# Two-layer expert kernel: layer 0 of the first two rows in native fp32, routing by one max and one index over rows on partitions

### What does this kernel compute?

```python
def layer0(x, cond, W_up, b_up, W_gate, b_gate, W_down, b_down):   # H = 256
    e = argmax(cond, axis=-1)
    up   = einsum('bsd,bhd->bsh', x, W_up[e])   + b_up[e][:, None, :]
    gate = einsum('bsd,bhd->bsh', x, W_gate[e]) + b_gate[e][:, None, :]
    return einsum('bsh,bdh->bsd', silu(up) * gate, W_down[e]) + b_down[e][:, None, :]

def layer1(x, cond, gate, up, down, sh_gate, sh_up, sh_down):      # I = 512
    w, sel = top_k(softmax(cond), 2);  w = w / w.sum(-1, keepdims=True)
    # dense_w[b, e] = w where e is one of sel[b], else 0
    out = sum_e dense_w[:, e] * (gelu(x @ gate[e]) * (x @ up[e])) @ down[e]
    return out + (gelu(x @ sh_gate) * (x @ sh_up)) @ sh_down

x = x + layer0(x, cond_8, ...)
x = x + layer1(x, cond_8, ...)
```

### Which lines change?

Routing: the conditions are also loaded as 8 rows on 8 partitions, and one max and one max_index on them give all indices; SyncE waits once for these. The broadcast conditions serve only the mixing weights. Rows 0 and 1 of layer 0 multiply raw fp32 weights by raw fp32 x, with no hi and lo parts of weights, x or hidden values. There are four raw w0 buffers instead of two, one pair of split buffers instead of two, and the biases are read from the raw buffer. x is still loaded as rows 0 to 2 and then rows 3 to 7, but is rounded row by row from row 2 on. 22 instead of 12 products of zeros stand ahead of layer 0, 3 instead of 5 ahead of layer 1. GpSimd waits for row 0's x1_lo before it splits expert weights.

```diff
 STEPS = MLPS * C1 // HALF
 H_RING = 3
+W0_RING = 4
 PS_RING = 2
 LAG = 2
 AHEAD = 2
...
-EARLY_X = AHEAD + 1
-assert B - 1 - EARLY_X == STEPS - 2
+EARLY_X = AHEAD
+FIRST_X = 3
+WARM = 22
...
-        w0_raw = [sb(f"w0_raw{j}", [P, W0]) for j in range(2)]
-        w0_hi = [sb(f"w0_hi{j}", [P, W0], F32R) for j in range(2)]
-        w0_lo = [sb(f"w0_lo{j}", [P, W0], F32R) for j in range(2)]
-        bias0 = [sb(f"bias0_{j}", [P, DOWN0 - BIAS0]) for j in range(2)]
-        half_bup0 = [sb(f"half_bup0_{j}", [P, C0]) for j in range(2)]
+        w0_raw = [sb(f"w0_raw{j}", [P, W0]) for j in range(W0_RING)]
+        w0_hi = sb("w0_hi", [P, W0], F32R)
+        w0_lo = sb("w0_lo", [P, W0], F32R)
+        half_bup0 = sb("half_bup0", [P, C0])
...
+        def raw0(b):
+            return w0_raw[b % W0_RING]
+
+        def bias0(b, c):
+
+            return raw0(b)[:, BIAS0 + c:BIAS0 + c + 1]
...
+            sp.dma_start(route_sb[:, :], cond.rearrange("(b e) -> b e", e=E)).then_inc(route_loaded, 16)
             sp.dma_start(cond_sb[:, :, :].rearrange("p b e -> p (b e)"),
                          cond.partition_broadcast(P)).then_inc(cond_loaded, 16)
...
             def load0(b):
 
-                sp.wait_ge(routed, b + 1)
-
-                if b >= 2 * AHEAD:
-                    sp.wait_ge(w0_lo_done, 2 * (b - 2 * AHEAD + 1))
-                elif b >= AHEAD:
-                    sp.wait_ge(up_gate0_lo_first, b - AHEAD + 1)
-                    sp.wait_ge(down0_lo_first, b - AHEAD + 1)
+                sp.wait_ge(routed, 1)
+                if b >= W0_RING:
+                    sp.wait_ge(x1_done, b - W0_RING + 1)
+                expert = sp.value_load(top_i[b:b + 1, 0:1], min_val=0, max_val=E - 1)
+                raw, w = raw0(b), w0_packed[bass.ds(expert, 1), :, :].rearrange("e p n -> (e p) n")
                 if b >= AHEAD:
-                    sp.wait_ge(bias0_ready, 2 * (b - AHEAD + 1))
-                expert = sp.value_load(top_i[0:1, b * E:b * E + 1], min_val=0, max_val=E - 1)
-                raw, w = w0_raw[b % 2], w0_packed[bass.ds(expert, 1), :, :].rearrange("e p n -> (e p) n")
-                if b >= AHEAD:
-                    sp.dma_start(raw[:, :], w).then_inc(w0_loaded[b % 2], 16)
+                    sp.dma_start(raw[:, :], w).then_inc(w0_loaded[b % W0_RING], 16)
                     return None
...
-                sp.wait_ge(routed, b + 1)
+                sp.wait_ge(routed, 1)
...
-                expert = sp.value_load(top_i[0:1, b * E + k - 1:b * E + k], min_val=0, max_val=E - 1)
+                expert = sp.value_load(top_i[b:b + 1, k - 1:k], min_val=0, max_val=E - 1)
                 sp.dma_start(w1_raw[k][b % 2][:, :],
                              w1_packed[bass.ds(expert, 1), :, :].rearrange("e p n -> (e p) n")
                              ).then_inc(w1_loaded[k][b % 2], 16)
...
-            sp.dma_start(x[:, EARLY_X * S:B * S], x_t[:, EARLY_X * S:B * S]).then_inc(x_loaded[1], 16)
+            sp.dma_start(x[:, FIRST_X * S:B * S], x_t[:, FIRST_X * S:B * S]).then_inc(x_loaded[1], 16)
...
             rest_shared(0)
-            rest_down0_first(0)
-            rest_down0_first(1)
             rest_shared(1)
+            rest_x(EARLY_X)
+            pool.wait_ge(x1_lo_done, 1)
             rest_w1(1, 0, 1, 0)
-            rest_w0(0, AHEAD + 1, 0)
+            rest_w0(AHEAD, 0)
             rest_w1(2, 0, 2, 0)
...
-            act.dma_start(x[:, 0:EARLY_X * S], x_t[:, 0:EARLY_X * S]).then_inc(x_loaded[0], 16)
-            act.wait_ge(x_loaded[0], 16)
-            nc.scalar.copy(x_hi[:, 0:EARLY_X * S], x[:, 0:EARLY_X * S]).then_inc(x_hi_done, 1)
-            act.wait_ge(top_d_done, 1)
-            nc.scalar.activation(top_e[:, :, :], top_d[:, :, :], ACT.Exp).then_inc(top_e_done, 1)
-
-            act.wait_ge(zeroed, 1)
-            nc.scalar.activation(table_out[:, 0:1], table_in[:, :], ACT.Silu)
+            act.dma_start(x[:, 0:FIRST_X * S], x_t[:, 0:FIRST_X * S]).then_inc(x_loaded[0], 16)
 
             def round_x(b):
                 if b == EARLY_X:
                     act.wait_ge(x_loaded[1], 16)
                 nc.scalar.copy(row(x_hi, b), row(x, b)).then_inc(x_hi_done, 1)
...
-            for n in range(2):
-                round_shared(n)
-            for b in range(AHEAD):
-                round_w0(b, b % 2, 1)
+            round_shared(0)
+            act.wait_ge(top_d_done, 1)
+            nc.scalar.activation(top_e[:, :, :], top_d[:, :, :], ACT.Exp).then_inc(top_e_done, 1)
+            nc.scalar.activation(table_out[:, 0:1], table_in[:, :], ACT.Silu)
+            round_shared(1)
             silu(0)
-            round_h0_first(0)
             silu(1)
+            nc.scalar.activation(table_out[:, 1:2], table_in[:, :], ACT.Gelu_apprx_tanh)
+            round_x(EARLY_X)
             round_w1(0, 0, 1, 0, first=True)
-            nc.scalar.activation(table_out[:, 1:2], table_in[:, :], ACT.Gelu_apprx_tanh)
             gelu(0, 0)
...
-            dve.wait_ge(cond_loaded, 16)
+            dve.wait_ge(route_loaded, 16)
+            nc.vector.max(route_v[:, :], route_sb[:, :]).then_inc(route_v_done, 1)
+            dve.wait_ge(route_v_done, 1)
+            nc.vector.max_index(top_i[:, :], route_v[:, :], route_sb[:, :]).then_inc(routed, 1)
...
-            for b in range(B):
-                step(nc.vector.max(top_v[:, b, :], cond_sb[:, b, :]))
-                nc.vector.max_index(top_i[:, b * E:(b + 1) * E], top_v[:, b, :], cond_sb[:, b, :]).then_inc(routed, 1)
-
+            dve.wait_ge(cond_loaded, 16)
+            for b in range(B - 1):
+                nc.vector.max(top_v[:, b, :], cond_sb[:, b, :])
+            step(nc.vector.max(top_v[:, B - 1, :], cond_sb[:, B - 1, :]))
             nc.vector.tensor_tensor(top_d[:, :, :], top_v[:, :, :], top_v[:, :, 0:1].to_broadcast([P, B, E]),
                                     ALU.subtract).then_inc(top_d_done, 1)
-
-
-            dve.wait_ge(x_hi_done, 1)
-            nc.vector.tensor_tensor(x_lo[:, 0:EARLY_X * S], x[:, 0:EARLY_X * S], x_hi[:, 0:EARLY_X * S].bitcast(F32),
-                                    ALU.subtract).then_inc(x_lo_first, 1)
...
-            def split_up_gate0(b):
-
-                lo, hi = W0_PIECES[0]
-                dve.wait_ge(w0_loaded[b], 16)
-                nc.vector.tensor_copy(w0_hi[b][:, lo:hi], w0_raw[b][:, lo:hi]).then_inc(up_gate0_hi_first, 1)
-                dve.wait_ge(up_gate0_hi_first, b + 1)
-                nc.vector.tensor_tensor(w0_lo[b][:, lo:hi], w0_raw[b][:, lo:hi],
-                                        w0_hi[b][:, lo:hi].bitcast(F32), ALU.subtract
-                                        ).then_inc(up_gate0_lo_first, 1)
-
-            def copy_bias(b, odd):
-
-                j = slot0(b)
-                dve.wait_ge(w0_loaded[odd], loaded(b, odd))
-                nc.vector.tensor_copy(bias0[j][:, :], w0_raw[odd][:, BIAS0:DOWN0]).then_inc(bias0_ready, 1)
-                nc.vector.tensor_scalar(half_bup0[j][:, :], w0_raw[odd][:, BIAS0:BIAS0 + C0], 0.5, None,
+            def halve_bias(b):
+
+                dve.wait_ge(w0_loaded[b % W0_RING], b // W0_RING * 16 + 16)
+                nc.vector.tensor_scalar(half_bup0[:, :], raw0(b)[:, BIAS0:BIAS0 + C0], 0.5, None,
                                         ALU.mult).then_inc(bias0_ready, 1)
...
             softmax_sum()
-            split_up_gate0(0)
-            copy_bias(0, 0)
-            split_up_gate0(1)
+            probabilities()
             product0(0)
-            copy_bias(1, 1)
-            rest_h0_first(0)
             residual0(0)
             round_x1(0)
             rest_x1(0)
             product0(1)
-            probabilities()
             product(0, 0, 0)
-            rest_h0_first(1)
             layer1(0, 0, first=True)
             for b in range(1, B):
                 layer1(b, b % 2, residual=b < B - 1, with0=b + AHEAD < B, last=b == B - 1)
 
...
+            def up0_first(b):
+
+                pe.wait_ge(w0_loaded[b], 16)
                 for bank, at, ready in zip(banks0(b), (UP0, GATE0), (up0_ready, gate0_ready)):
                     for c in range(C0):
                         cols = slice(at + c * P, at + (c + 1) * P)
-                        last = product3(chunk(bank, c), w0_hi[j][:, cols], w0_lo[j][:, cols],
+                        last = nc.tensor.matmul(chunk(bank, c), raw0(b)[:, cols], row(x, b), start=True, stop=True)
+                    last.then_inc(ready, 1)
+
+            def down0_first(b):
+
+                pe.wait_ge(down0_loaded[b], 16)
+                for c in range(C0):
+                    pe.wait_ge(h0_done, b * C0 + c + 1)
+                    cols = slice(DOWN0 + c * D, DOWN0 + (c + 1) * D)
+                    last = nc.tensor.matmul(out0_ps[:, 0:S], raw0(b)[:, cols], chunk(h0[slot0(b)], c),
+                                            start=c == 0, stop=c == C0 - 1)
+                last.then_inc(out0_ready, 1)
+
...
                     if first and s == 0:
```

(177 more changed lines are left out.)

### Where does the old version spend its time?

One profiled execution on the slowest core, in us unless ns is written; L12 is line 12 of the kernel. 1 busy time (PEld: TensorE's weight loads), 2 busy tenths in 40 slices (PEclk: granted clock), 3 DMA queues, 4 the chain that ended last, 5 costly groups with the idle time before them and its releaser, 6 DMA issues.

```text
span 144.9 us, 2587 instructions
## 1 busy us (share of the span) xinstructions
PE 135.1 (93%) x929; PEld 127.3 (88%) x929; DVE 85.8 (59%) x182; ACT 69.1 (48%) x119; POOL 59.1 (41%) x41
## 2 busy tenths in 40 slices
PE   5838769999999999999999999999999999999992
PEld 4537569999999999999999999999999999999991
DVE  1599886966944766358564674476535855325231
ACT  3276835478334751465426733466246521742310
POOL 0019423849912663239320960276524800570000
PEclk9986977999999999999999999999999999999999
DMA  2488799100654055602680076206520376001001
GB/s 85 180 230 286 234 390 374 47 0 0 217 173 160 2 187 152 243 3 29 243 297 15 0 253 241 90 0 210 173 94 0 64 209 233 5 0 36 0 0 36
DMA packets 5771, 18.82 MB, mean 130 GB/s; under 512 B 768, under 2 KB 2048, under 8 KB 5760
## 3 DMA queue, kind: packets, MB, share of 16 engines
q1 hardware_dynamic: 5616, 18.27, 37.1%
q10 hardware_dynamic: 144, 0.39, 0.7%
HBM read 17.62 MB, written 1.05 MB: 129 GB/s over the span
## 4 chain that ended last, share of the span: by engine, by line
PE 85%; DVE 7%; DMA 5%; issue 1%; SPq 0%
PE out_ps L753 29%; PE gate_ps L647 9%; PE gate_ps L651 9%; PE gate_ps L648 9%; PE up_ps L648 9%; PE up_ps L647 9%; PE up_ps L651 9%; DMA cond_sb<-cond 3%; DMA w_raw<-w 2%; DVE x_lo L569 2%; PE out_ps L651 2%; PE out_ps L648 1%; PE out_ps L647 1%; DVE w_hi L505 1%; DVE top_i L471 1%
## 5 line engine op out<-in xcount | busy, mean ns | idle before, releaser
L404 ACT ACTIVATE gelu_h<-gate_ps 128x512 f32<-128x512 f32 (+1 forms) x49 | 28.9, 591 | 53.3 <-PE gate_ps L651 53.2
L297 POOL TENSOR_TENSOR w_lo<-w_raw,w_hi 128x1024 fp32r<-128x1024 f32 x16 | 38.2, 2389 | 31.9 <-ACT w_hi L365 31.2
L753 PE MATMUL out_ps<-h,w_raw 128*128 128x256 f32 x192 | 48.8, 378 | 0.0
L580 DVE SCALAR_TENSOR_TENSOR h<-gelu_h,mix,up_ps 128x512 f32<-128x512 f32 (+1 forms) x33 | 24.0, 731 | 29.6 <-PE up_ps L651 28.0
L647 PE MATMUL gate_ps<-x_hi,w_hi 128*128 128x256 f32 x110 | 37.7, 342 | 0.5 <-DVE w_lo L507 0.5
L753 PEld LDWEIGHTS out_ps<-h,w_raw 128*128 128x128 f32 x192 | 32.8, 188 | 2.7
L647 PE MATMUL up_ps<-x_hi,w_hi 128*128 128x256 f32 x110 | 32.2, 292 | 0.0
L648 PE MATMUL gate_ps<-x_hi,w_lo 128*128 128x256 f32 x110 | 31.2, 284 | 0.0
L651 PE MATMUL gate_ps<-x_lo,w_hi 128*128 128x256 f32 x110 | 31.1, 283 | 0.0
L648 PE MATMUL up_ps<-x_hi,w_lo 128*128 128x256 f32 x110 | 31.0, 282 | 0.0
L651 PE MATMUL up_ps<-x_lo,w_hi 128*128 128x256 f32 x110 | 31.0, 281 | 0.0
(11 more groups left out here) (78 smaller groups left out, 123.8 us busy)
## 6 DMA issues: line engine op xcount, KB each, us to landing
w_raw<-w SPq DMA_DIRECT2D x16, 768.0 KB, 4.4
w_raw<-w SPq DMA_DIRECT2D x6, 386.5 KB, 4.4
out_t<-x SPq DMA_DIRECT2D x8, 128.0 KB, 4.4
w_raw<-shared SPq DMA_DIRECT2D x3, 256.0 KB, 4.6
x<-x_t SPq DMA_DIRECT2D x1, 640.0 KB, 7.3
w_raw<-w SPq DMA_DIRECT2D x2, 258.5 KB, 2.9
x<-x_t ACTq DMA_DIRECT2D x1, 384.0 KB, 4.3
w_raw<-w SPq DMA_DIRECT2D x2, 128.0 KB, 2.9
```

The costliest lines, as they stand in the source:

```text
L297: nc.gpsimd.tensor_tensor(w1_lo[k][:, lo:hi], w1_raw[k][odd][:, lo:hi], w1_hi[k][:, lo:hi].bitcast(F32), ALU.subtract).then_inc(w1_split[k ...
L404: nc.scalar.activation(gelu_h[s % H_RING][:, cols], gate1_ps[s % PS_RING][:, cols], ACT.Gelu_apprx_tanh).then_inc(gelu_done, 1)
L580: ins = nc.vector.scalar_tensor_tensor(h[r][:, cols], gelu_h[r][:, cols], mix[:, bass.ds(b * TOP_K + k - 1, 1)], up, ALU.mult, ALU.mult)
L753: last = nc.tensor.matmul(out1_ps[:, 0:S], raw[:, lo:lo + D], chunk(h[r], c), start=s == 0 and c == 0, stop=s == STEPS - 1 and c == HALF - 1)
```

### How long did it take before?

| what | value |
|---|---|
| time, median of 3 runs | 145.37 us (145.23 to 145.41) |
| profiled execution | 146.72 us, span 144.9 us, mean granted clock 0.976 |
| busy | PE 135.1 us (93%), PEld 127.3, DVE 85.8, ACT 69.1, POOL 59.1 |
| chain that ended last | PE 85%, DVE 7%, DMA 5% |
| native fp32 products (L753), two of them on the chain of waits | 0.86 us |
| a pass of fp32r, from start to start at full clock | about 0.117 us |
| second x load, 640 KB, issue to landing | 7.3 us |
| rounding one expert's gate and up weights on ScalarE (L365) | 1.04 us |

### What happened to the run time?

Change in run time: +2.9%.

| | before | changed |
|---|---|---|
| median | 145.4 us | 149.63 us (148.97 to 150.34) |
| ratio | 1 | 1.0288, 95% interval 1.0261 to 1.0315 |
| profiled execution, span | 146.72 us, 144.9 us | 148.89 us, 147.1 us |

The change makes the kernel 4.2 us slower. One thing about the first trace of before matters for what follows: its execution took 146.72 us, 1.3 us above the median. A second trace of it is among the experiments.

The account below looks back on a forecast made before the run. The prediction took the chain up to the third layer-1 product group's start as the bound, with gap-free TensorE work after it. It summed -2.2 + 1.5 + 0.2 = -0.5 us and predicted 144.8 us, range 142.4 to 146.8.

Parts of the forecast that it names:

- Routing and native fp32 bring the start of layer 1 forward, which alone is worth 3 to 5 us: Ahead of layer 1: weight load issued near 4.5 us, no later splits, no x1_lo wait; layer 1 3 to 5 us earlier.
- The third product group starts 2.2 us earlier than before, at 21.2 us: Row 0's layer 1: second x load lands about 17.2 us, then rounding and splits; start near 21.2 us instead of 23.43.
- Half-speed clock costs 1.5 us, half of an estimated 3 us: TensorE after idling some 4 us before the third product group: an estimated 3 us at 1.2 GHz costs 1.5 us.
- The native down product adds 0.2 us: After the third product group's start: the native fp32 down product was forecast to add 0.2 us.
- All that follows is gap-free TensorE work, so the end moves with that start: After the third product group starts: TensorE works without gaps, so the kernel's end moves with that start.
- The strongest other side: x near 18.5 us, the clock low for longer, 146.6 us: Strongest way to a slower end: x lands near 18.5 us, clock low for longer, 146.6 us; chance of slower 0.35.

### Why was the prediction wrong?

The main cause of the slowdown is one wait. In the changed kernel ScalarE rounds row 2 of x ahead of expert 1's weights, and this rounding waits for the second x load, which does not even hold row 2. ScalarE stood still for 4.35 us and GpSimd split the weights late. TensorE idled 4.93 us ahead of the third product group of layer 1, the first that reads these weights, and then ran at 1.2 GHz. With only that wait moved to row 3 the kernel took 142.45 us instead of 149.63, less than the 145.4 of before.

The prediction named this wait, but its sum of gain and wait came to -0.5 us, or 144.9 us, written as 144.8; the measured change was +4.2 us. Step by step:

- *Routing and native fp32 bring the start of layer 1 forward, which alone is worth 3 to 5 us.* Right in the main. The first weight load is issued at 3.52 us (before: 6.24; estimated: 4.5), and layer 0's first product is at 8.92 us (before: 9.63; estimated: near 9). Row 0's layer 1 starts 2.65 us earlier than in the first trace of before (14.31 and 16.96 us), somewhat less than forecast. But with the wait moved and the tensors at before's addresses the whole kernel took 141.40 us, 4.0 less than before. How these 4.0 us divide was not measured. One part is the clock, which stayed at 1.00 in this kernel and has half-speed stretches in the one before. Another is the wait of TensorE for x1_lo, the low part of layer 0's result, which went as predicted. Before, GpSimd's split of expert 1's weights ran from 16.75 to 19.11 us, and VectorE's x1_lo beside it took 2.52 us; now, with GpSimd made to wait, it takes 0.43. The Trainium skill's page "SBUF — State Buffer" (Terms) says that VectorE and GpSimd share a port pair which one of them holds for a whole instruction; these two durations agree.
- *The third product group starts 2.2 us earlier than before, at 21.2 us.* This is the step that failed (its terms add up to 21.0 us, a small slip). The second x load landed at 18.4 us, not at 17.2: from its issue at 10.22 it took 8.17 us (before: 7.3). So the group started at 22.32 us. And the 23.43 us it was compared with came from an execution 1.3 us above the median: a second trace of the kernel before, of an execution close to the median, has 22.34 us. So the term of -2.2 us measured 0.0 against that one (-1.1 against the first trace), and the wait ate the whole gain of the first step.
- *Half-speed clock costs 1.5 us, half of an estimated 3 us.* Right in kind, too small: the granted clock was 0.50 for 4.5 us, until 26.8 us, and filling the idle time with products of zeros, which kept it at 1.00, took 2.2 us off (147.41 us). The Trainium skill says in "TensorE: Matmul & The Clock Gate" (What's actually happening) that "the default state is throttled, and activity releases the throttle"; the row after the 4.93 us of idle time (0.50) and the one after the filling (1.00) agree. But in the second trace of the kernel before the clock was still 0.50 from 13.0 to 17.6 us, though TensorE was busy in nearly all of it.
- *The native down product adds 0.2 us.* Right: at a clock of 1.00 TensorE needed 4.64 us from the start of the third group to the second down product of row 0 with it (the kernel with the wait moved), and 4.39 us without (the second trace of before).
- *All that follows is gap-free TensorE work, so the end moves with that start.* It missed a term. The later rows have no gaps, but each plain step (the gate and up products of one step and the down product of another) takes 2.267 us instead of 2.243, at a granted clock of 1.00, because x, x1 and the tensors from the layer 1 weights on lie at other addresses. Putting them back at the old ones, in the kernel with the wait moved, took 1.05 us off and gave steps of 2.242 us.
- *The strongest other side: x near 18.5 us, the clock low for longer, 146.6 us.* That is what happened, and it was still 3 us short: 1.1 us by the start it was reckoned from, 1 us by the pace of the later rows, and the rest is not placed.

The sum from the medians: -4.0 (the change without the wait and at the old addresses) + 1.05 (addresses) + 7.2 (the wait: 4.2 of it the later start, 2.2 the clock, 0.8 not placed) = +4.2 us. From the trace of the changed kernel and the second trace of before: start of the third group 0.0, to the second down product of row 0 +2.3 (clock, and a native down product), to the end of the span +0.9 more (pace), 3.2 us in all. The rest is the choice of executions: the profiled one of the changed kernel was 0.7 us below its median, that of before 0.2 above.

### What carries over to other kernels?

When an engine's program gets a new instruction ahead of old ones, ask what its wait is for: here a wait on a load that holds none of the instruction's data sat in front of the whole chain, and a gain of 4 us ahead of it was lost. Compare the profiled execution's own time with the median before taking a start time from its rows: here they were 1.3 us apart, more than the forecast gain. An idle stretch of TensorE can be paid twice: the 4.93 us here once as a wait and once, by 2.2 us, at half clock after it, while the 0.53 us that were left with the wait moved were followed by a clock of 1.00.

### What did the runs show that was not expected?

Padding alone, with no instruction changed, moved the kernel before from 145.4 to 147.95 us, some 1.9 us of it by the pace of the later rows: at a granted clock of 1.00 a step of two native products and twelve fp32r passes took 2.243, 2.267, 2.290 or 2.298 us by where x, x1 and the tensors from the layer 1 weights on lie, and the same in each kernel of the same layout. Starting x at a multiple of 64 bytes is not enough (2.298 us was with it). Which of the addresses counts, and by what rule, is open.

The half-speed stretches in the first 25 us of the same kernel fall on different work from one execution to the next, with the same mean clock of 0.976. In one trace a part fell on the first two product groups of layer 1 (third group at 23.43 us). In the other all fell on layer 0 (22.34 us), where it cost nothing at the third group, as TensorE went on with layer 1 only when VectorE had row 0's x1 ready, at 19.44 and 19.49 us.
